# Attention stage written out, weighted values after the key projection, scatters with a table of words

## What was changed

The loop of the first stage is replaced by all 37 steps written out for each engine. TensorE's weighted values (tile t-1) now come after the query and key projections (tile t+1) instead of ahead of them. The words of all the tiles are made once by GpSimd in a table `token`; ScalarE copies a tile's words into `pay` with an instruction of its own, and GpSimd's two instructions for them in each step are gone. ScalarE fills `pay` for tile t-2 in step t, where it filled it for tile t-3. The scatters no longer wait for the weighted values.

```diff
--- before.py
+++ after.py
@@ -145,7 +145,7 @@
         hot_any = sb("hot_any", [P, J, E + 1], BF16)
         rowhot = sb("rowhot", [P, K, J, E + 1])
         rows_of = sb("rows_of", [P, 2, K * J], U32)
-        token = sb("token", [P, K, J])
+        token = sb("token", [P, NG, K, J])
         pay = sb("pay", [P, 2, K, J, RW])
 
         blocks_of = sb("blocks_of", [P, E])
@@ -276,7 +276,7 @@
         s_skip_sign = sem("skip_sign")
         s_top_kept = sem("top_kept")
         s_rank_made = sem("rank_made")
-        s_token_next = sem("token_next")
+        s_tokens = sem("tokens")
         s_pay_made = sem("pay_made")
         s_word_made = sem("word_made")
         s_sent0 = sem("sent0")
@@ -387,14 +387,9 @@
         def tile(a, n, j):
             return a[:, bass.ds(n * J + j, 1), :]
 
-        def pipeline(eng, step):
-
-            for t in range(-2, 5):
-                step(t, t % 2)
-            with eng.Fori(5, NG - 4, 2) as t:
-                step(t, 1)
-                step(t + 1, 0)
-            for t in range(NG - 3, NG + 3):
+        def pipeline(step):
+
+            for t in range(-2, NG + 3):
                 step(t, t % 2)
 
         def apart(eng, *waits):
@@ -502,7 +497,7 @@
             load_first(5, s_x_early[5])
             sp.wait_ge(s_zeros_set, 1)
             sp.wait_ge(s_bd_zeroed, 2)
-            pipeline(nc.sync, step)
+            pipeline(step)
             for n in range(LATE):
                 zero_results(n)
 
@@ -595,6 +590,15 @@
                                                  k_bd[:, :, at], start=False, stop=(j == J - 1),
                                                  tile_position=(0, b * T))
                     m.then_inc(s_s_made, 1)
+                n = t + 1
+                if live(n):
+                    pe.wait_ge(s_hT_made, n + 1)
+                    if isinstance(n, int) and n == 0:
+                        pe.wait_ge(s_qkv_in, QKV)
+                    nc.tensor.matmul(ps[:, 4, :], wq[:].rearrange("c h s -> c (h s)"), hT[:],
+                                     start=True, stop=True).then_inc(s_q_made, 1)
+                    nc.tensor.matmul(ps[:, 6, :], wk[:].rearrange("c h s -> c (h s)"), hT[:],
+                                     start=True, stop=True).then_inc(s_k_made, 1)
                 n = t - 1
                 if live(n):
                     apart(pe, (s_p_bd, n * BD + BD),
@@ -606,15 +610,6 @@
                                                  p_bd[:, :, (j * H + h) * T:(j * H + h + 1) * T],
                                                  start=True, stop=True, tile_position=(0, h * HS))
                     m.then_inc(s_o_made, 1)
-                n = t + 1
-                if live(n):
-                    pe.wait_ge(s_hT_made, n + 1)
-                    if isinstance(n, int) and n == 0:
-                        pe.wait_ge(s_qkv_in, QKV)
-                    nc.tensor.matmul(ps[:, 4, :], wq[:].rearrange("c h s -> c (h s)"), hT[:],
-                                     start=True, stop=True).then_inc(s_q_made, 1)
-                    nc.tensor.matmul(ps[:, 6, :], wk[:].rearrange("c h s -> c (h s)"), hT[:],
-                                     start=True, stop=True).then_inc(s_k_made, 1)
                 n = t + 1
                 if live(n):
                     wait(pe, s_v_copied, n)
@@ -674,7 +669,7 @@
                     m.then_inc(s_noise_turned, 1)
 
             pe.wait_ge(s_pool_consts, 1)
-            pipeline(nc.tensor, step)
+            pipeline(step)
 
 
             def rows_in(i, slot):
@@ -817,12 +812,15 @@
                     wait(act, s_o_made, n - 1)
                     nc.scalar.activation(v_sb[:, odd].rearrange("p j c -> p (j c)"), ps[:, 5, :],
                                          ACT.Copy).then_inc(s_v_copied, 1)
-                n = t - 3
-                if live(n):
-                    wait(act, sent[odd], pair(n, odd, SENT))
+                n = t - 2
+                if live(n):
+                    wait(act, sent[par], pair(n, par, SENT))
                     if isinstance(n, int) and n == 0:
                         act.wait_ge(s_pay_zeroed, 1)
-                    nc.scalar.activation(pay[:, odd, :, :, 0:C], z2[:, odd].unsqueeze(1).to_broadcast([P, K, J, C]),
+                        act.wait_ge(s_tokens, 1)
+                    nc.scalar.activation(pay_u[:, par, :, :, C], token[:, bass.ds(n, 1)].rearrange("p a k j -> p (a k) j"),
+                                         ACT.Copy).then_inc(s_word_made, 1)
+                    nc.scalar.activation(pay[:, par, :, :, 0:C], z2[:, par].unsqueeze(1).to_broadcast([P, K, J, C]),
                                          ACT.Copy).then_inc(s_pay_made, 1)
 
                 if isinstance(t, int) and t in (0, 1):
@@ -843,7 +841,7 @@
 
             nc.scalar.preload_act_table_set("natural_log_exp_and_others")
             act.wait_ge(s_pool_consts, 1)
-            pipeline(nc.scalar, step)
+            pipeline(step)
 
 
             act.wait_ge(s_route, NG * ROUTE)
@@ -1040,7 +1038,7 @@
                     ev.transpose(pT[:, par].rearrange("p j h t -> p (j h t)"),
                                  pn[:].rearrange("p j h t -> p (j h t)")).then_inc(s_pT_made, 1)
 
-            pipeline(nc.vector, step)
+            pipeline(step)
 
 
             dve.wait_ge(s_route, NG * ROUTE)
@@ -1204,8 +1202,8 @@
 
             g.affine_select(below[:], below[:], pattern=[[1, E], [-1, E]], compare_op=ALU.is_ge, fill=0.0, base=0,
                             channel_multiplier=0).then_inc(s_pool_consts, 1)
-            g.iota(token[:], [[1, K], [K * P, J]], base=0, channel_multiplier=K,
-                   allow_small_or_imprecise_dtypes=True).then_inc(s_token_next, 1)
+            g.iota(token[:], [[K * G, NG], [1, K], [K * P, J]], base=0, channel_multiplier=K,
+                   allow_small_or_imprecise_dtypes=True).then_inc(s_tokens, 1)
             for e in range(4):
                 load_raw(e)
             g.memset(pay[:], 0.0).then_inc(s_pay_zeroed, 1)
@@ -1217,14 +1215,9 @@
                 odd = 1 - par
                 n = t - 3
                 if live(n):
-                    apart(pool, (sent[odd], pair(n, odd, SENT)),
-                                (s_token_next, n + 1))
-                    g.tensor_copy(pay_u[:, odd, :, :, C], token[:]).then_inc(s_word_made, 1)
-                    apart(pool, (s_word_made, n + 1))
-                    g.tensor_scalar(token[:], token[:], float(K * G), None, ALU.add).then_inc(s_token_next, 1)
                     apart(pool, (s_route, n * ROUTE + ROUTE),
-                                (s_pay_made, n + 1),
-                                (s_o_made, upto(n + 4)))
+                                (s_word_made, n + 1),
+                                (s_pay_made, n + 1))
                     for k in range(K):
                         for j in range(J):
                             g.indirect_dma_start(rows, bass.IndirectOffsetOnAxis(
@@ -1241,7 +1234,7 @@
                 g.tensor_tensor(wcut[slot][:, :, HF:2 * HF], raws[slot].rearrange("p (w f) -> p w f", w=2),
                                 wcut[slot][:, :, 0:HF].bitcast(F32), ALU.subtract).then_inc(s_cut_low, 1)
             pool.wait_ge(s_pay_zeroed, 1)
-            pipeline(nc.gpsimd, step)
+            pipeline(step)
 
 
             def scatter(i, slot):
```

## The computation

```python
def _L0_rec_ref(x, noise, ..., top_k):                    # x: 512, 32, 128
    h = _layer_norm(x, ln1_w, ln1_b)
    q, k, v = (einsum('btc,hcs->bhts', h, W) for W in (Wq, Wk, Wv))
    wei = softmax(where(causal, einsum('bhts,bhus->bhtu', q, k) * scale, NEG_INF))
    attn = einsum('bhtu,bhus->bhts', wei, v).transpose(0, 2, 1, 3).reshape(B, T, C)
    x = x + attn @ Wo + bo
    nx = _layer_norm(x, ln2_w, ln2_b)
    noisy = nx @ Wr + br + noise * softplus(nx @ Wn + bn)
    _, idx = top_k(noisy, 2)
    router_out = softmax(where(topmask(idx), noisy, NEG_INF))
    non_skip = sigmoid(nx @ Wsk + bsk)[..., 0] <= 0.5
    for e in range(8):                                    # only the two chosen experts count
        fe = relu(nx @ W1[e] + b1[e]) @ W2[e] + b2[e]
        expert_out += router_out[..., e:e + 1] * fe
    return where(non_skip[..., None], x + expert_out, x)
```

## Where the time went without the edit

| what | us |
|---|---|
| median of three runs (791.68 to 795.68) | 794.64 |
| the profiled execution's own time | 794.59 |
| its span in the trace | 792.8 |
| first and last start of the `pay` copy on ScalarE | 92.3 and 446.7 |
| first and last start of the word copy on GpSimd | 62.3 and 456.9 |
| last scatter issued by | 467.0 |
| last scatter landed by (2.25 us later, in the chain) | 469.25 |
| first matrix work of the expert stage | 473.4 |

### Its profile

The page is one execution under the profiler, slowest core; times in us unless marked ns, Lnnn a source line. Parts: engine busy times, 40 slices in busy tenths (PEclk is TensorE's granted clock), DMA queues, the critical chain, the costliest instruction groups (busy, mean ns, idle before and its releaser), DMA issues.

```text
span 792.8 us, 18722 instructions
## 1 busy us (share of the span) xinstructions
PE 536.6 (68%) x4556; PEld 413.8 (52%) x4556; DVE 558.5 (70%) x2097; ACT 500.7 (63%) x1081; POOL 440.8 (56%) x504
## 2 busy tenths in 40 slices
PE   2564778888788878888765009999999999720000
PEld 1333556666566656666554007777777777620000
DVE  5435578877787787778773506777777788718998
ACT  3644688888878888888763107888888888700000
POOL 8611077777777677777776740666666666630000
PEclk9868899999999999999985558999999999965555
DMA  8845345454554455455446637666666666309998
GB/s 234 264 147 171 93 117 144 137 150 120 142 141 125 129 140 150 117 140 142 120 114 140 174 112 277 230 233 235 232 231 236 232 234 227 135 29 321 339 335 269
DMA packets 139196, 143.85 MB, mean 181 GB/s; under 512 B 25250, under 2 KB 109315, under 8 KB 139168
## 3 DMA queue, kind: packets, MB, share of 16 engines
q1 hardware_dynamic: 108704, 115.18, 47.8%
q0 software_dynamic: 13568, 19.96, 8.0%
q10 hardware_dynamic: 16896, 8.39, 3.5%
HBM read 73.86 MB, written 62.78 MB: 172 GB/s over the span
## 4 chain that ended last, share of the span: by engine, by line
PE 23%; issue 10%; DVE 7%; POOL 6%; DVEq 2%; ACT 1%; DMA 1%; POOLq 0%; SPq 0%; ACTq 0%
POOL expert_rows L1230 6%; PE ps L574 4%; PE ps L698 3%; PE ps L699 3%; PE ps L700 3%; DVE z L1144 3%; PE ps L710 3%; PE ps L711 3%; PE ps L712 3%; DVE z L1149 2%; ACT hhi L867 1%; DVEq L1144 1%; DVE hlo L1125 1%; DVE yT L1105 1%; DMA hhi<-expert_results 1%
## 5 line engine op out<-in xcount | busy, mean ns | idle before, releaser
L1230 POOL DMA_INDIRECT expert_rows<-pay,rows_of x256 | 255.1, 997 | 131.3 <-issue 81.9
L1250 POOL DMA_INDIRECT expert_results<-z,words x128 | 136.0, 1063 | 106.0 <-DVE z L1111 74.7
L741 ACT ACTIVATE z<-xres,shift,rstd 128x128 f32 (+1 forms) x256 | 105.1, 483 | 33.8 <-DVE shift L974 33.1
L1125 DVE TENSOR_TENSOR hlo<-h,hhi 128x512 fp32r<-128x512 f32 x128 | 89.7, 701 | 46.4 <-ACT hhi L867 45.3
L865 ACT ACTIVATE h<-ps,w1x 128x512 f32<-128x512 f32 x128 | 88.3, 690 | 35.3 <-PE ps L700 31.3
L867 ACT ACTIVATE hhi<-ps,w1x 128x512 fp32r<-128x512 f32 x128 | 87.2, 682 | 0.0
L574 PE MATMUL ps<-ident,z 128*128 128x128 f32 x256 | 43.1, 294 | 42.6 <-ACT z L741 42.6
L604 PE MATMUL ps<-hlo,v_sb 128*32 128x128 f32 x1024 | 37.8, 293 | 37.4 <-DMA hlo<-pT 25.8
L710 PE MATMUL ps<-hhi,w2x 128*128 128x512 f32 x128 | 56.6, 442 | 4.2 <-issue 4.2
L933 DVE BATCH_NORM_STATS2 stats<-xres 128x6 f32 (+1 forms) x256 | 52.7, 278 | 4.0 <-DMA xres<-in_r_x 3.8
L574 PEld LDWEIGHTS ps<-ident,z 128*128 128x128 f32 x256 | 31.0, 154 | 45.5 <-ACT z L741 33.1
(11 more groups left out here) (156 smaller groups left out, 1347.1 us busy)
## 6 DMA issues: line engine op xcount, KB each, us to landing
w1x<-split_weights SPq DMA_DIRECT2D x33, 514.0 KB, 3.7
w2x<-split_weights SPq DMA_DIRECT2D x33, 512.5 KB
expert_results<-zeros SPq DMA_DIRECT2D x32, 512.0 KB
pay<-expert_rows SPq DMA_DIRECT2D x33, 264.0 KB, 3.5
xres<-in_r_x SPq DMA_DIRECT2D x32, 256.0 KB, 5.3
hhi<-kT SPq DMA_DIRECT2D x128, 64.0 KB
hlo<-pT SPq DMA_DIRECT2D x128, 64.0 KB
hhi<-expert_results SPq DMA_DIRECT2D x16, 512.0 KB, 5.6
```

Source lines behind the costliest of these rows:

```text
L741: m = nc.scalar.activation(z[:, j:j + 1], tile(xres, n, j), ACT.Identity, bias=shift[:, which, j:j + 1], scale=rstd[:, which, j:j + 1])
L1125: ev.tensor_tensor(hlo[:, c], h32[:, c % 2], hhi[:, c].bitcast(F32), ALU.subtract).then_inc(s_h_lo, 1)
L1230: g.indirect_dma_start(rows, bass.IndirectOffsetOnAxis(ap=rows_of[:, odd, k * J + j:k * J + j + 1], axis=0), pay[:, odd, k, j, :], None, b ...
L1250: g.indirect_dma_start(results, bass.IndirectOffsetOnAxis(ap=words[:, slot, j:j + 1], axis=0), yrow[slot][:, j, :], None, bounds_check=K * ...
```

## Timing with the edit

Run time went down by 3.7%.

The changed kernel takes 763.56 us, median of nine runs (760.68 to 767.74), against 793.42 us for the kernel before (median of ten). The ratio is 0.9629, 95% interval 0.9605 to 0.9652: 29.9 us less. The profiled execution took 764.84 us with a span of 763.1 us, against 792.8 us before.

A forecast was written before the change was run, and what follows sets the result against it. GpSimd was taken to bound the first stage at about 11.2 us a tile; its end would move from 469 us to about 452 or 440, a gain of 17 to 29, taken as 23: 772 us, range 756 to 790.

The forecast's parts named there:

- GpSimd sets the end, and frees itself with the words: First stage: GpSimd, about 11.2 us a tile, ends last; without the words a tile costs 10.2 us and it stops bounding.
- Scatters start some 6 us sooner: Start of the stage: the change lets GpSimd begin its scatters some 6 us sooner; the first was held for the weighted values.
- The moved weighted values have slack: TensorE: putting the weighted values later in the step costs the ring no pace; no size given.
- The ring: ScalarE, TensorE and VectorE in the first stage, said to bound it once GpSimd is relieved, at about 11 us a tile.
- The ring keeps its pace of about 11 us; the register work is mostly hidden: First stage: writing out the steps saves mostly hidden register work, so ScalarE, TensorE and VectorE stay at about 11 us.
- Of ScalarE's 16.4 us of waits for landed scatters some 10 go: ScalarE's copy into pay: some 10 of 16.4 us of scatter waits go, less up to 5 for the words.
- The ring's part of the sum: End of the first stage: with fewer ScalarE waits, the last route is out near 440 us; the copy before ended at 446.7.
- The sum's upper end: End of the first stage: about 440 us if all ScalarE's waits go, against 469; a gain of 29 us.
- The slower case: First stage: code fetch starves TensorE, or pay waits for scatters every step; one us more in 32 steps, about 805; chance 0.10.
- the shorter tail: End of the first stage: after the last route, only the last tile's scatters remain, 10.2 us and 2.25 us to land.

## Looking back

### Why the prediction was right, and where it missed

The kernel went from 793.4 to 763.6 us, a gain of 29.9 us, where 772 us with 756 to 790 was forecast. Three parts of the change share the gain, and the largest is the order of TensorE's work, which lets the first row numbers of the attention stage out 12.0 us sooner. With the old order put back alone the kernel took 783.7 us, 20 us more; with the words, the later fill of the scatter buffer and the held scatters put back, 779.1 us, 15.6 us more; with the loop put back, 770.5 us, 6.9 us more. These sum to some 43 us, over the 29.9 us, so the parts lean on each other: the order alone, on the kernel before, gained 10.1 us.

- **GpSimd sets the end, and frees itself with the words.** Right for the end. In the kernel before it hardly rested, with 22.5 us from the last row numbers to the last landed scatter; afterwards it waits 29.7 us for row numbers and that tail is 12.8 us, where 12.45 us was forecast. But its relief alone doesn't change the pace: the row numbers came every 11.52 us before, and still every 11.53 us with the loop put back in the changed kernel, where GpSimd has no words to make. Its cost of 11.2 us a tile was read in the written-out end of the stage; in the loop most tiles took it 11.3 us or more. Nor were the words the larger cost of this part: put back alone, they took some 6 us. With all of the part put back the scatters began 9.4 us later than in the changed kernel (89.30 against 79.90 us), which points to the hold and the fill for the rest; these two weren't separated.
- **Scatters start some 6 us sooner.** Mis-sized: 17.5 us (97.39 to 79.90). Some 5.4 us came from the hold and the fill, as counted: the scatters began 7.0 us after the first row numbers, held for the weighted values, and now begin 1.6 us after. The other 12.0 us came from row numbers that were out sooner, which the forecast didn't see.
- **The moved weighted values have slack.** This is the step that failed. From 90 us on they nearly had it in the kernel before: they waited 6.7 us in all, in five places, for the spread of the probabilities (`hlo<-pT`). In the first steps they didn't: they waited 5.8, 7.3 and 6.0 us for it, and the query and key projections stood behind them on TensorE. The spread was late because SyncE had issued four stores of 512 KB ahead of it. With the old order but those stores moved behind the spread, the kernel took 766.6 us in place of 783.7. A part of the delay is the issuing of the stores, 3.15 us of SyncE's time; the rest is that the spread, once issued, took longer to land. The Trainium skill, "DMA: Bandwidth & Descriptors", section "Queues, rings and completion order", states that SyncE's DMAs share one row of rings and that each DMA engine consumes the descriptors of a ring in order. The traces agree: the weighted values began 4.5, 3.1 and 2.6 us after the spread's issue ended with the stores in front, and 1.4 us after with the stores behind.
- **The ring keeps its pace of about 11 us; the register work is mostly hidden.** The second half failed. Between the 4th and the 27th tile the pace went from 11.52 to 11.15 us a tile, 8.3 us in all, and with the loop back it was 11.53 us. The instructions of VectorE and ScalarE are as long as before; from the residual add to the normalised rows one ordinary step takes 4.61 us in the loop and 4.37 us written out. So the loop's cost sat between dependent instructions of three engines, where no group of the page shows it as busy; that it is register work is inferred.
- **Of ScalarE's 16.4 us of waits for landed scatters some 10 go.** Missed: 14.9 us stayed, now ahead of the copy of the words. The ring's part of the sum, last row numbers near 440 us in place of 446.7, was met in size from another cause: from the first to the last row numbers 9.8 us were gained, 8.3 of them at the pace that goes with the loop. That agreement is luck. The sum's upper end was also a little off: 446.7 less 16.4 plus 12.45 us gives 443 us, not 440.
- **The slower case.** It didn't come. Instruction fetch rose from 28 packets and 0.32 MB to 66 packets and 0.78 MB, and the ordinary steps got shorter. The wait for scatters of two tiles before showed up as 14.9 us in seven places, not in every step.

So one term came as it was reasoned, the shorter tail, 9.7 us where 10.0 was counted. The ring's term came near its size by another cause, and 12.0 us at the start lay outside the forecast. Without these the three stretches that are left give 17.7 us (9.8 and 9.7, less 1.8 in the later stages), the lower end of the 17 to 29 us that were forecast.

### What to carry to other kernels

Read the first steps of a pipeline apart from its ordinary ones. TensorE's older work, waiting for a DMA, held up younger work behind it, and at the start, with stores of 512 KB ahead in the queue, each wait was six times what it was later: with the old order put back, 6.2 us on average in the first three steps and 1.0 us in the later ones. When two such orders meet, TensorE's and a DMA queue's, either one can be mended: the time was 763.6 us with TensorE's order changed and 766.6 us with the stores moved. Both together weren't tried. And when two engines are close to each other (here 11.07 us a tile for GpSimd with the words and 11.15 us for the ring), relief of the one that ends last is worth only what the next one leaves.

### What the runs showed that wasn't expected

In all eight traces GpSimd pauses at the same two places, after its 113th and its 225th scatter, 112 apart, 1.7 to 4.9 us each, whether the steps are a loop or written out and whether the scatters start early or late. In the kernel before, the one in the middle of the stage:

```profile
258.85 1.06 POOL L1230 DMA_INDIRECT expert_rows<-pay,rows_of  x1 [0.74 <-issue]
...
262.11 1.43 POOL L1230 DMA_INDIRECT expert_rows<-pay,rows_of  x1 [2.20 <-issue]
```

No wait in the trace accounts for it. That it goes by the count of scatters is what the traces show; its cause stays open.
